# Block transposes on VectorE for one unit in four of a decoder's self-attention, and its value products ahead of the scores

## The diff under test

Each group's first unit has its probabilities transposed by VectorE, in blocks of 32x32, straight from one SBUF tile to another; TensorE's four transposes and ScalarE's copy out of PSUM are left out for that unit. In the first group the block above the diagonal that is zero by the causal mask is zeroed once. In a group's second unit TensorE runs the products with the values ahead of the scores. In the scores the batches are taken in rising order; the slots of the first unit differ from those of the others.

```diff
+            def transposes(s, g):
+                dve.wait_ge(pn_ready, s + 1)
+                if isinstance(g, int) and g == 0:
+                    for r in range(2):
+                        dve.memset(pT[SLOT * r + BLOCK:SLOT * (r + 1), :, 0:BLOCK], 0.0).then_inc(pT_zero, 1)
+                else:
+                    dve.wait_ge(z_ready, s * 2)
+                dve.transpose(pT[:, :, BLOCK:SLOT], probn[:, :, BLOCK:SLOT]).then_inc(blocks_done, 1)
+                for r in range(2):
+                    upper = slice(SLOT * r, SLOT * r + BLOCK)
+                    dve.transpose(pT[upper, :, 0:BLOCK], probn[upper, :, 0:BLOCK])
+                dve.wait_ge(blocks_done, g + 1)
+                for r in range(2):
+                    upper, lower = slice(SLOT * r, SLOT * r + BLOCK), slice(SLOT * r + BLOCK, SLOT * (r + 1))
+                    ins = dve.transpose(pT[upper, :, BLOCK:SLOT], probn[lower, :, 0:BLOCK])
+                ins.then_inc(pt_ready, 1)
...
                     if i == 0 and not first:
+                        transposes(s, g)
                         add_o(g - 1)
...
@@ scalar engine, a group's units
-                    else:
-                        evac_pT(s - 1)
+                    elif i == 0:
+                        evac_pT(g - 1, G - 1)
+                    elif i > 1:
+                        evac_pT(g, i - 1)
...
@@ tensor engine, scores
-                for t, c, r in ((t, c, r) for t in range(4) for c in range(2) for r in range(2)):
-                    b = 4 * t + 2 * r + c
+                for b in range(NB):
+                    slot, r = (b // 2, b % 2) if s % G == 0 else (b // 4 * 2 + b % 2, b // 2 % 2)
...
-                    mm = pe.matmul(b_s[SLOT * r:SLOT * r + S, t * P + SLOT * c:t * P + SLOT * c + S],
+                    mm = pe.matmul(b_s[SLOT * r:SLOT * r + S, slot * SLOT:slot * SLOT + S],
                                    qT[:, cols], kT[:, cols], start=True, stop=True)
...
@@ tensor engine, a group's units
-                    else:
+                    elif i != 1:
                         transposes(s - 1)
+                    if i == 1:
+                        pv(s - 1, 0, g, first)
                     scores(s, begin)
...
-                    else:
-                        pv(s - 1, i - 1, g, first and i == 1)
+                    elif i > 1:
+                        pv(s - 1, i - 1, g)
...
@@ tensor engine, last group
             qk_unit(last + 1, 1)
-            transposes(last)
+            pv_unit(last, 0)
             scores(last + 1)
-            pv_unit(last, 0)
```

More of the change, by code:

```diff
@@ L22 @@
 SLOT = 64
+BLOCK = 32
 ROWS = SLOT + S
@@ L167, in build @@
         t_ready, pt_ready = sem("t_ready"), sem("pt_ready")
+        blocks_done, pT_zero = sem("blocks_done"), sem("pT_zero")
         z_ready, z_hi, z_lo = sem("z_ready"), sem("z_hi"), sem("z_lo")
@@ L387, in norm @@
                 if not first:
-                    pool.wait_ge(t_ready, s)
+                    pool.wait_ge(pt_ready, s)
                 pool.tensor_tensor(probn[0:ROWS, :, 0:S], prob[0:ROWS, :, 0:S],
@@ L513, in evac_qk, with evac_pT @@
                 act.copy(dst[:, (n // 2) * HALF:(n // 2 + 1) * HALF], b_qk[n % 2][:, 0:HALF]).then_inc(qk_evac, 1)
-            def evac_pT(s):
-                act.wait_ge(t_ready, s + 1)
+            def evac_pT(g, i):
+                act.wait_ge(t_ready, g * (G - 1) + i)
                 act.copy(pT[0:ROWS, :, 0:S],
@@ L613, in _ @@
                     split_hi(n, qk_cols(n, G - 1), w_landed(n, NG - 1))
-            evac_pT(last - 1)
+            evac_pT(LAST - 1, G - 1)
             evac_z_hi(last - 1, G - 1)
@@ L629, in _ @@
                     split_hi(O_, half(O_, 0), w_landed(O_, NG - 1))
-            evac_pT(last)
             split_hi(O_, half(O_, 1), w_landed(O_, NG - 1))
@@ L637, in _ @@
                 evac_qk(last + 2, n)
-            evac_pT(last + 1)
+            evac_pT(LAST, 1)
             evac_z_hi_unit(last + 1, 1)
@@ L704, in _ @@
             split_hi(K_, w1_cols, w_landed(K_, NG))
-            evac_pT(last + 2)
+            evac_pT(LAST, 2)
             evac_q2(0)
@@ L709, in _ @@
             evac_z_hi_unit(last + 2, 2)
-            evac_pT(last + 3)
+            evac_pT(LAST, 3)
             evac_z_hi_unit(last + 3, 3)
@@ L902, in _ @@
             evac_z_lo(last - 1, G - 1)
+            transposes(last, LAST)
             add_o(LAST - 1)
@@ L1030, in sub2 @@
                 elif p < 2:
-                    dve.wait_ge(*((p2_zeroed, 1), (t_ready, NH))[p])
+                    dve.wait_ge(*((p2_zeroed, 1), (t_ready, NH - NG))[p])
                 dve.wait_ge(max2_done, p + 1)
```

## The program it belongs to

```python
q = jnp.einsum('bsd,hed->bhse', x, W_Q)
k = jnp.einsum('bsd,hed->bhse', x, W_K)
v = jnp.einsum('bsd,hed->bhse', x, W_V)
scores = jnp.einsum('bhse,bhme->bhsm', q, k) * scale
scores = jnp.where(causal, jnp.float32(-1000000000.0), scores)
pattern = jax.nn.softmax(scores, axis=-1)
z = jnp.einsum('bhsm,bhme->bhse', pattern, v)
out = jnp.einsum('bhse,hde->bsd', z, W_O)
...
x = _layernorm(x + out)
```

## Where the time went without the edit

| | before |
|---|---|
| median of 3 runs | 284.75 us |
| the profiled execution, its own time | 285.32 us |
| its span, first to last instruction | 283.6 us |
| TensorE products busy | 274.4 us (97%) |
| TensorE weight loads busy | 242.6 us (86%) |
| VectorE busy | 152.0 us (54%) |
| ScalarE busy | 150.0 us (53%) |
| GpSimd busy | 93.6 us (33%) |
| share of TensorE in the chain that ended last | 90% |

### Its profile

The page is one execution under the profiler, slowest core; times in us unless marked ns, Lnnn a source line. Parts: engine busy times, 40 slices in busy tenths (PEclk is TensorE's granted clock), DMA queues, the critical chain, the costliest instruction groups (busy, mean ns, idle before and its releaser), DMA issues.

```text
span 283.6 us, 8145 instructions
## 1 busy us (share of the span) xinstructions
PE 274.4 (97%) x3404; PEld 242.6 (86%) x3404; DVE 152.0 (54%) x316; ACT 150.0 (53%) x305; POOL 93.6 (33%) x114
## 2 busy tenths in 40 slices
PE   7989999999999999999999999999999998999993
PEld 3768999889999988999998899999898767889992
DVE  3565677711155441115554011555798999467675
ACT  3574676640267754035775403636569956753342
POOL 7514335610126621022662002412313674521003
PEclk9999999999999999999999999999999999999999
DMA  7822900440000161000014100200000000000012
GB/s 204 233 73 82 363 7 3 138 181 15 0 2 2 38 254 31 14 0 2 2 62 164 23 9 2 75 5 0 2 2 3 2 2 2 2 1 2 0 40 92
DMA packets 9459, 15.17 MB, mean 53 GB/s; under 512 B 3600, under 2 KB 6416, under 8 KB 9424
## 3 DMA queue, kind: packets, MB, share of 16 engines
q1 hardware_dynamic: 9280, 14.53, 15.9%
q10 hardware_dynamic: 144, 0.13, 0.1%
HBM read 12.82 MB, written 0.92 MB: 48 GB/s over the span
## 4 chain that ended last, share of the span: by engine, by line
PE 90%; DMA 3%; ACT 2%; DVE 1%; SPq 1%; issue 1%; POOL 0%; POOLq 0%
PE b_qk L1151 30%; PE b_vo L1151 29%; PE b_st L1225 5%; PE b_z L1242 5%; DMA raw<-weights 3%; PE b_st L1151 3%; PE b_st L1209 2%; PE b_z L1465 2%; PE b_qk L1423 2%; PE b_z L1258 2%; PE b_st L1434 2%; PE b_vo L1452 1%; PE b_vo L1391 1%; PE b_z L1151 1%; PE b_vo L1494 1%; PE b_qk L1417 1%
## 5 line engine op out<-in xcount | busy, mean ns | idle before, releaser
L513 ACT COPY qkT<-b_qk 128x448 f32<-128x448 f32 x64 | 34.0, 532 | 55.6 <-PE b_qk L1151 55.2
L396 POOL TENSOR_TENSOR w_l<-raw,w_h 128x256 fp32r<-128x256 f32 (+1 forms) x43 | 41.3, 976 | 48.6 <-ACT w_h L499 48.6
L1151 PE MATMUL b_qk<-xt_h,w_h 128*128 128x448 f32 x120 | 44.3, 369 | 0.0
L1151 PE MATMUL b_qk<-xt_l,w_h 128*128 128x448 f32 x120 | 43.6, 363 | 0.0
L1151 PE MATMUL b_qk<-xt_h,w_l 128*128 128x448 f32 x120 | 43.5, 363 | 0.0
L389 POOL TENSOR_TENSOR probs<-probs,rinv 120x448 f32<-120x448 f32 x16 | 15.1, 942 | 61.8 <-DVE rinv L833 61.8
L822 DVE TENSOR_TENSOR probs<-b_st,mask 120x448 f32<-120x448 f32 x16 | 10.0, 624 | 44.9 <-PE b_st L1225 44.9
L852 DVE TENSOR_TENSOR acc<-b_vo,acc 128x512 f32<-128x512 f32 (+1 forms) x16 | 10.0, 624 | 44.4 <-PE b_vo L1151 44.4
L1151 PE MATMUL b_vo<-w_h,z_h 128*128 128x256 f32 x112 | 31.7, 283 | 0.0
L1151 PE MATMUL b_vo<-w_h,z_l 128*128 128x256 f32 x112 | 31.3, 280 | 0.0
L1151 PE MATMUL b_vo<-w_l,z_h 128*128 128x256 f32 x112 | 31.3, 280 | 0.0
(11 more groups left out here) (182 smaller groups left out, 600.3 us busy)
## 6 DMA issues: line engine op xcount, KB each, us to landing
raw<-weights SPq DMA_DIRECT2D x17, 512.0 KB, 4.6
v<-v SPq DMA_DIRECT2D x56, 16.0 KB
acc<-x SPq DMA_DIRECT2D x1, 896.0 KB, 7.6
raw<-weights SPq DMA_DIRECT2D x2, 384.0 KB, 9.1
out<-acc SPq DMA_DIRECT2D x3, 256.0 KB, 2.2
ctx_raw<-ctxT SPq DMA_DIRECT2D x2, 238.0 KB, 8.8
xraw<-xT SPq DMA_DIRECT2D x2, 224.0 KB, 3.6
xraw<-xT SPq DMA_DIRECT2D x1, 448.0 KB, 5.1
```

Of the source, the lines that this page charges most:

```text
L396: pool.tensor_tensor(cols(w_l), cols(raw), cols(w_h).bitcast(F32), ALU.subtract).then_inc(w_lo[m], 1)
L513: act.copy(dst[:, (n // 2) * HALF:(n // 2 + 1) * HALF], b_qk[n % 2][:, 0:HALF]).then_inc(qk_evac, 1)
L1151: last = pe.matmul(out_, a, b, start=(start and n == 0), stop=(stop and n == len(steps) - 1), **kw)
```

## Forecast, written ahead of the run

The prediction took TensorE, busy for 97% of the span, to bound the kernel. Its terms summed as 284.75 - 2.0 (transposes) + 2.1 (stall) + 1.1 (scores' order) = about 285.9 us, range 284.0 to 287.8.

## Timing with the edit

Run time went up by 0.94%.

The changed kernel takes 287.57 us, the median of 5 runs (287.0 to 288.31), against 284.82 us (284.67 to 285.7) for the kernel before in the same session. The ratio is 1.0094, with a 95% interval of 1.0067 to 1.012: slower by 2.75 us.

A forecast was written before the change was run, and what follows sets the result against it.

The forecast's parts named there:

- a new wait: Projections after a group's second unit: TensorE stalls for ScalarE's late copy of the first bank, about +2.1 us in all.
- The gain: One set of four TensorE transposes removed in each of four groups, 4 x 0.50 = 2.0 us saved.
- VectorE hides its work: VectorE's five block transposes fall while TensorE works on values and output projection for some 20 us; expected hidden.
- The order of the scores: Scores in 12 of 16 units: pairs in one output half may overlap less, 0 to 0.2 us a unit, 1.1 us in all.

## Review

### Why the prediction was right in its direction and short in its size

**Forecast and outcome.** A slowdown to 285.9 us was forecast; it came to 287.57 us, near the upper end of the range, with 2.75 us lost where 1.15 were expected.

**The main cause, as forecast, was a new wait.** With the products with the values moved ahead of the scores, the next unit's projections start straight behind the scores. ScalarE handles its queue in order: it stands in front of the exponential of those scores, and only behind it copies out the first projection bank, which TensorE needs again. The copy comes too late once in every group, by 0.79, 0.56, 0.56 and 0.86 us. With nothing changed but ScalarE's copy set ahead of that exponential, the span from the cross-attention's first key product to the end fell from 263.3 us to 260.5, that of the kernel before, and the time to 285.53 us. With the products put back behind the scores the same span was 261.2 us and the time 285.81.

**The size of that term was the step that was most off.** 2.1 us were forecast, as three stalls of 0.61 us and one of 0.2; 2.8 are the gaps alone, and 3.2 with the first product behind each gap, which takes 0.1 us more. Two groups came near the forecast of 0.61 us. The first group was put at 0.2 us, because key products lie behind its scores; but there two casts of weights (0.69 us) stand on ScalarE between exponential and copy, and the gap was 0.79. The trace of the kernel before had the number: key products and casts stood there already, and the copy ended 0.28 us ahead of the bank's next use, so taking away 1.09 us of products leaves it 0.81 us late. The last group, whose units are two heads for half of the batches, was put at 0.61 and had 0.86: TensorE started 0.3 us later behind the copy than elsewhere, for a reason that no run settles.

**The gain was right as a removal and wrong as a saving.** Four sets of transposes at 0.50 us did go, 2.0 us. But with the transposes alone moved to VectorE, and both orders left as they were, the kernel took 285.49 us against 284.87, no gain. The transposes had covered ScalarE's copy of the last projections: without them the scores took 1.25 us in place of 0.97. And later projections were issued more slowly. In the changed kernel itself, what follows the projections starts 0.09 us later without the transposes, 0.35 us in four groups, which the forecast left out.

**VectorE hides its work, as forecast.** With its five block transposes kept, TensorE's transposes put back with nothing reading them, and both orders on TensorE as before, the kernel took 284.66 us against 284.86.

**The order of the scores** was put at 1.1 us for 12 units. Its direct cost is 0.04 us a unit, 0.5 us in all. The reason given, that pairs of products for one half of the output rows overlap less, is not what the traces show: products start 52 ns apart in either order, and only the last product's second pass comes 0.04 us later, once a unit. In the changed kernel putting the old order back gained nothing (287.47 us), since more projections fell into the wider spacing. That this term was 0.6 us too high made up, by luck, for part of what the others were short of.

**What no term held: the spacing of the projections.** Their products of 448 columns, 24 to a unit, start 0.200 us apart in every set of the kernel before from 23 us on, and 0.2035 or 0.207 on average in some sets of the changed one, without a wait and at a granted clock of 1.00. That is 0.14 us for a whole set at 0.207, some 0.8 us in all: 0.3 in two first units and about 0.5 inside the stalled sets. It comes without a wait (with the copy set ahead of the exponential the third unit's set still took 5.06 us in place of 4.91), and it comes in the kernel before if only the scores' order is changed (5.05 us, time 286.4 us against 284.86). It went when TensorE's sequence was that of before, whatever VectorE did. So it goes with TensorE's own sequence of small products; by what mechanism stays open.

### What to carry to other kernels

When work is taken off the bounding engine, ask first what that work was covering. Here 0.5 us of transposes hid a copy on ScalarE and 1.08 us of products hid an exponential, and both waits came back as TensorE's. When an instruction moves in one queue, move its partner in the other queues too: a copy that frees a bank belongs ahead of an instruction whose input is not there yet. Here that removed the stall, and still no kernel with fewer transposes on TensorE was faster than the one before: 285.53 us with the copy moved, 285.49 with both orders put back, against 284.87.

### What the runs showed of the hardware

The same 448-column products, in streams without a wait at a granted clock of 1.00, start 0.200 us apart, or 0.199 and 0.208 in turn (0.2035 on average), or 0.204 and 0.209 in turn (0.207). Most sets keep one spacing for all 24, some go over to a wider one midway: with the copy set ahead of the exponential, the fourth unit's set of the second group runs at 0.200 us for its first half and at 0.2035 behind it. The Trainium skill, "TensorE: Matmul & The Clock Gate", section "Back-to-back issue gap", gives the gap of an isolated product, in ns, as the columns over 2.4 plus 2.5; an estimate from it is 189 ns for 448 columns. The streams measured here, 200 to 207 ns, lie above it, and the measurement decides. Right behind the whole output projection of a group every set of the eight kernels ran at 0.200 us.

VectorE's block transpose of 256 float32 columns took 0.45 us over 128 partitions and 0.39 to 0.44 us over 32: a quarter of the partitions took nearly as long.

The 16 score products of 56 columns of a unit, 32 passes, take 0.97 us when each goes to the other half of the output rows than the one before, and 1.01 us in pairs; a product starts every 52 ns in both, and the second pass of the last one comes 0.04 us later.
